# Column logits of a soft-MoE stage: full-precision products per token tile instead of three rounded products over both, with ScalarE's logit copies reordered

**Trace summary.** The page is one execution under the profiler, slowest core; times in us unless marked ns, Lnnn a source line. Parts: engine busy times, 40 slices in busy tenths (PEclk is TensorE's granted clock), DMA queues, the critical chain, the costliest instruction groups (busy, mean ns, idle before and its releaser), DMA issues.

```text
span 163.1 us, 4059 instructions; the slowest of 8 cores (161.9 to 163.1 us)
## 1 busy us (share of the span) xinstructions
PE 154.4 (95%) x1573; PEld 135.0 (83%) x1573; DVE 97.3 (60%) x226; ACT 109.6 (67%) x341; POOL 84.9 (52%) x76
## 2 busy tenths in 40 slices
PE   7899999999999999988889999989999999999993
PEld 7779777777778767565788899989999999999992
DVE  4385966269468958998737859366343252414352
ACT  3088777999647749695218972999966868685700
POOL 4269445984826605574330008960858567393800
PEclk9999999999999999999999999999999999999999
DMA  4999999920000009999991000000699994000001
GB/s 80 222 294 295 318 299 303 286 97 0 4 0 0 6 4 277 276 278 320 304 301 56 0 0 4 0 0 0 205 287 291 330 272 168 0 4 0 0 0 64
DMA packets 13986, 23.02 MB, mean 141 GB/s; under 512 B 784, under 2 KB 11024, under 8 KB 13840
## 3 DMA queue, kind: packets, MB, share of 16 engines
q1 hardware_dynamic: 13968, 22.77, 46.5%
HBM read 22.51 MB, written 0.26 MB: 140 GB/s over the span
## 4 chain that ended last, share of the span: by engine, by line
PE 65%; DVE 11%; ACT 11%; DMA 3%; issue 3%; DVEq 2%; POOL 2%; SPq 1%; POOLq 0%
PE banks L1570 13%; PE banks L114 9%; PE banks L115 8%; PE banks L116 8%; PE banks L1242 6%; PE banks L1303 4%; DMA queries<-in_queries 3%; DVE neg_max L864 3%; ACT col_prob L720 3%; PE banks L1167 2%; PE banks L1200 2%; PE banks L1332 2%; DVE w_split_hi L1083 1%; ACT row_exp L742 1%; ACT log L726 1%
## 5 line engine op out<-in xcount | busy, mean ns | idle before, releaser
L391 POOL TENSOR_TENSOR prob<-prob,rsum 128x512 f32<-128x512 f32 (+2 forms) x24 | 23.9, 1002 | 18.2 <-DVE rsum L871 14.0
L573 ACT ACTIVATE prob<-banks,neg_max 128x256 f32<-128x256 f32 (+1 forms) x64 | 26.1, 429 | 6.4 <-DVE neg_max L864 5.9
L503 POOL TENSOR_TENSOR w_split_lo<-early_w,w_split_hi 128x2048 fp32r<-128x2048 f32 x4 | 19.1, 4787 | 19.1 <-DVE w_split_hi L1083 13.9
L1089 DVE TENSOR_TENSOR hid_lo<-banks,hid_hi 128x512 fp32r<-128x512 f32 x16 | 11.1, 692 | 24.7 <-ACT hid_hi L780 24.7
L503 POOL TENSOR_TENSOR w_split_lo<-late_w,w_split_hi 128x2048 fp32r<-128x2048 f32 x4 | 18.4, 4588 | 13.2 <-ACT w_split_hi L785 13.2
L775 ACT ACTIVATE banks<-banks,lasting 128x128 f32<-128x128 f32 x64 | 17.9, 345 | 3.0 <-PE banks L1570 2.7
L114 PE MATMUL banks<-w_split_hi,hid_hi 128*128 128x256 f32 x64 | 18.7, 292 | 0.5 <-DVE hid_lo L1089 0.5
L116 PE MATMUL banks<-w_split_lo,hid_hi 128*128 128x256 f32 x64 | 18.1, 283 | 0.0
L115 PE MATMUL banks<-w_split_hi,hid_lo 128*128 128x256 f32 x64 | 18.1, 283 | 0.0
L864 DVE TENSOR_REDUCE neg_max<-banks 128x2 f32<-128x512 f32 (+1 forms) x24 | 15.5, 672 | 3.5 <-PE banks L1242 2.9
L1570 PE MATMUL banks<-inp,early_w 128*128 128x128 f32 x128 | 14.9, 275 | 0.0
(11 more groups left out here) (172 smaller groups left out, 397.5 us busy)
## 6 DMA issues: line engine op xcount, KB each, us to landing
early_w<-in_w SPq DMA_DIRECT2D x8, 1024.0 KB, 13.2
late_w<-in_w SPq DMA_DIRECT2D x8, 1024.0 KB, 15.3
slot_emb<-in_slot_embeds SPq DMA_DIRECT2D x1, 1024.0 KB, 13.5
b<-in_b SPq DMA_DIRECT2D x1, 1024.0 KB, 7.3
cross_kv<-in_cross_kv SPq DMA_DIRECT2D x1, 641.0 KB, 8.8
cross_q<-in_cross_q SPq DMA_DIRECT2D x1, 641.0 KB, 10.9
values<-in_values SPq DMA_DIRECT2D x1, 384.0 KB, 6.6
out<-in_out SPq DMA_DIRECT2D x1, 384.0 KB, 9.0
```

The lines of the kernel that those rows point to most:

```text
L391: nc.gpsimd.tensor_tensor(rows, rows, along(rsum[:, g % ROWS, own], "p (s a) -> p s a", (P, own.stop - own.start, size), a=1), ALU.mult).t ...
L503: nc.gpsimd.tensor_tensor(part.lo[:], w2_of(e), part[:].hi_value(), ALU.subtract).then_inc(w2_lo, 1)
L573: m = nc.scalar.activation(prob[:, r, s * size:(s + 1) * size], score_bank(g)[:, s * size:(s + 1) * size], ACT.Exp, bias=neg_max[:, r, s:s ...
```

**Old kernel.**

| what | value |
|---|---|
| time, median of 3 (lowest, highest) | 164.88 us (164.65, 164.94) |
| the profiled execution: its own time | 164.87 us |
| its span, slowest core | 163.1 us |
| granted TensorE clock, every core | 1.000 |
| busy share: PE, PEld, DVE, ACT, POOL | 95%, 83%, 60%, 67%, 52% |
| chain that ended last, by engine | PE 65%, DVE 11%, ACT 11% |
| its share in the expert products (L1570, L114, L115, L116) | 13%, 9%, 8%, 8% |

**Computes.**

```python
x = x + attn(layernorm(x)); x = x + xattn(layernorm(x), ctx_1024)      # x: 8 x 256 x 256
# then x = x + ffn(layernorm(x)):
xn = rmsnorm(x, norm_gamma)
sn = rmsnorm(slot_embeds, slot_norm_gamma)                             # 8 experts x 128 slots x 256
logits = jnp.einsum('bnd,esd->bnes', xn, sn)
dispatch = jax.nn.softmax(logits, axis=1)                              # over tokens
combine = jax.nn.softmax(logits.reshape(b, n, e * s), axis=-1)         # over experts and slots
slots = jnp.einsum('bnd,bnes->besd', xn, dispatch)
h = gelu(jnp.einsum('besd,edh->besh', slots, w1) + b1)
eo = jnp.einsum('besh,ehd->besd', h, w2) + b2
out = jnp.einsum('bmd,bnm->bnd', eo.reshape(b, e * s, DIM), combine)
```

**Change tried.**

- slot_t and xt3 are plain float32 tiles. ScalarE writes each whole; VectorE's subtractions (split_slots, split_xt3) are gone, and so are TensorE's waits for them. A memory pointer keeps the later tiles where they were.
- The column logits are float32 products, one token tile (128 columns) at a time: the first tile of pairs 0 to 2 comes before the transposes of the second token tile, that of pair 3 behind them, and then the second tile of all four pairs.
- The filler products between the two transposes go from 11 to 2, the 3 behind the second transposes go, and 2 and 4 stand around the first transposes of the dispatch.
- ScalarE copies the logits of pairs 0 and 1 behind the third exponentials and the rounding of dispatch 2, those of pairs 2 and 3 behind the rounding of dispatch 3.
- VectorE rounds the second expert's w2 (round_weights(1)) behind the two row maxima.

The diff, with only the lists of semaphore names left out:

```diff
@@ -159,7 +159,8 @@
     prob = keep.sb("prob", [P, ROWS, 2 * S])
     ctx_t = keep.sb("ctx_t", [P, C, S])
     slot_t_at = keep.at
-    slot_t = keep.halves("slot_t", [P, C, E * SLOTS])
+    slot_t = keep.sb("slot_t", [P, C, E * SLOTS])
+    keep.at = slot_t_at + 2 * HK * D * 4
     early_w1, early_w2 = keep.sb("early_w1", [P, EARLY, C, HID]), keep.sb("early_w2", [P, EARLY, HK, D])
@@ -218,7 +219,7 @@
     square = third.sb("square", [P, D])
     routed_at = third.at
     xl, xn3 = third.sb("xl", [P, T, D]), third.sb("xn3", [P, T, D])
-    xt3 = third.halves("xt3", [P, C, S])
+    xt3 = third.sb("xt3", [P, C, S])
     raw_max, col_max, col_sum, col_inv = (third.sb(n, [P, EP, 2]) for n in ("raw_max", "col_max", "col_sum", "col_inv"))
     row_max, comb_sum, comb_inv = (third.sb(n, [P, T]) for n in ("row_max", "comb_sum", "comb_inv"))
@@ -600,10 +601,10 @@
                 act.wait_ge(ctx_psum, 2 * T - 1 + C)
                 nc.scalar.copy(xn3_split.hi[:, t, :], xn3[:, t, :]).then_inc(xn3_hi, 1)
 
-            def split_xt3(t):
+            def copy_xt3(t):
                 act.wait_ge(xt3_psum, t + 1)
                 cols = slice(t * P, (t + 1) * P)
-                nc.scalar.copy(xt3.hi[:, :, cols], bank[6 + t][:, :D].rearrange("p (c n) -> p c n", c=C)).then_inc(xt3_hi, 1)
+                nc.scalar.copy(xt3[:, :, cols], bank[6 + t][:, :D].rearrange("p (c n) -> p c n", c=C)).then_inc(xt3_ready, 1)
 
             def copy_prob(g):
                 act.wait_ge(pt_psum, g + 1)
@@ -618,15 +619,15 @@
                     act.wait_ge(slot_sq, e)
                 nc.scalar.activation(square[:], slot_emb[:, e, :], ACT.Square, accum_out=slot_ss[:, e:e + 1]).then_inc(slot_sq, 1)
 
-            def round_slots(j):
+            def scale_slots(j):
 
                 act.wait_ge(slot_psum, j + 1)
                 if j == 0:
                     act.wait_ge(gamma_scaled, 2)
                 for c in range(C):
-                    m = nc.scalar.activation(slot_t.hi[:, c, j * 2 * SLOTS:(j + 1) * 2 * SLOTS], slot_bank(j)[:, c * 2 * SLOTS:(c + 1) * 2 * SLOTS],
+                    m = nc.scalar.activation(slot_t[:, c, j * 2 * SLOTS:(j + 1) * 2 * SLOTS], slot_bank(j)[:, c * 2 * SLOTS:(c + 1) * 2 * SLOTS],
                                              ACT.Copy, scale=slot_gamma[:, c:c + 1])
-                m.then_inc(slot_hi, 1)
+                m.then_inc(slot_ready, 1)
 
             def scale_gammas():
@@ -668,7 +669,7 @@
             slot_squares(1)
             exponentials(6)
             exponentials(7)
-            round_slots(0)
+            scale_slots(0)
             slot_squares(2)
             slot_squares(3)
             slot_squares(4)
@@ -680,15 +681,15 @@
             exponentials(10)
             exponentials(11)
             copy_ctx()
-            round_slots(1)
+            scale_slots(1)
             exponentials(12)
             exponentials(13)
             exponentials(14)
             copy_prob(11)
             exponentials(15)
-            round_slots(2)
+            scale_slots(2)
             copy_prob(13)
-            round_slots(3)
+            scale_slots(3)
             copy_prob(15)
             act.wait_ge(xq_in, DMA)
             nc.scalar.mul(xbq_scaled[:], xbq, SCALE).then_inc(bias_scaled, 1)
@@ -706,7 +707,7 @@
             copy_last_ctx(0)
             copy_last_ctx(1)
             for t in range(T):
-                split_xt3(t)
+                copy_xt3(t)
                 split_xn3(t)
@@ -743,19 +744,19 @@
                                      accum_out=comb_sum[:, t:t + 1]).then_inc(row_exp_ready, 1)
 
             col_exponentials(0)
-            copy_logits(0)
             col_exponentials(1)
-            copy_logits(1)
             split_dispatch(0)
             col_exponentials(2)
             split_dispatch(1)
             col_exponentials(3)
+            copy_logits(0)
             copy_inputs(0)
             split_dispatch(2)
+            copy_logits(1)
+            split_dispatch(3)
             copy_logits(2)
             copy_logits(3)
             copy_inputs(1)
-            split_dispatch(3)
             row_exponentials(0)
             copy_inputs(2)
             row_exponentials(1)
@@ -924,24 +925,11 @@
                     dve.wait_ge(q2_psum, C + c + 1)
                     nc.vector.tensor_scalar(qt2[:, c, P:], query_bank(1, c), SCALE, xbq_scaled[:, c:c + 1], ALU.mult, ALU.add).then_inc(q2_ready_dve, 1)
 
-            def split_xt3(t):
-                cols = slice(t * P, (t + 1) * P)
-                dve.wait_ge(xt3_hi, t + 1)
-                nc.vector.tensor_tensor(xt3.lo[:, :, cols], bank[6 + t][:, :D].rearrange("p (c n) -> p c n", c=C), xt3[:, :, cols].hi_value(), ALU.subtract).then_inc(xt3_lo, 1)
-
             def invert_slots():
                 dve.wait_ge(slot_root, 2)
                 nc.vector.tensor_scalar(slot_clamped[:], slot_norm[:], 1e-12, None, ALU.max)
                 dve.drain()
                 nc.vector.reciprocal(slot_inv[:], slot_clamped[:]).then_inc(slot_inverse, 1)
-
-            def split_slots(j):
-                dve.wait_ge(slot_hi, j + 1)
-                for c in range(C):
-                    part = slot_t[:, c, j * 2 * SLOTS:(j + 1) * 2 * SLOTS]
-                    m = nc.vector.scalar_tensor_tensor(part.lo, slot_bank(j)[:, c * 2 * SLOTS:(c + 1) * 2 * SLOTS], slot_gamma[:, c:c + 1], part.hi_value(),
-                                                       ALU.mult, ALU.subtract)
-                m.then_inc(slot_lo, 1)
 
             values()
             mask_by_head()
@@ -967,7 +955,6 @@
             copy_prob(4)
             inverse(6)
             inverse(7)
-            split_slots(0)
             maximum(8)
             copy_prob(5)
             maximum(9)
@@ -981,7 +968,6 @@
             invert_slots()
             inverse(10)
             inverse(11)
-            split_slots(1)
             maximum(12)
             maximum(13)
             copy_prob(8)
@@ -997,10 +983,8 @@
             copy_prob(12)
             inverse(15)
             layer_norm(xn2, 1, 0).then_inc(xn_ready, 1)
-            split_slots(2)
             copy_prob(14)
             copy_xt2(0)
-            split_slots(3)
             copy_ctx(0, 1)
             maximum(16)
             maximum(17)
@@ -1038,9 +1022,7 @@
             residual(1, 1)
             statistics(2, 1)
             centred(1)
-            split_xt3(0)
             routed(1)
-            split_xt3(1)
 
 
             def col_maximum(j):
@@ -1115,9 +1097,9 @@
 
             dve.wait_ge(col_psum, EP)
             round_weights(0)
-            round_weights(1)
             row_maximum(0)
             row_maximum(1)
+            round_weights(1)
 
 
             split_combine(0)
@@ -1311,7 +1293,7 @@
 
                 if layer == 0:
                     if t == 0:
-                        pe.wait_ge(slot_lo, 1)
+                        pe.wait_ge(slot_ready, 1)
                     copied_probs(PAIRS // T * t + PAIRS // T // parts * (part + 1))
                 else:
                     copied_probs(PAIRS + STEPS2 // T * t + STEPS2 // T // C * (c + 1))
@@ -1344,7 +1326,7 @@
                 if (layer or t) and 0 in features:
                     pe.wait_ge(x_ready, layer * T + t)
                 if layer == t == 0:
-                    pe.wait_ge(slot_lo, 2)
+                    pe.wait_ge(slot_ready, 2)
                 if (layer, t) == (0, 1):
                     pe.wait_ge(q2_ready, C)
                 if (layer, t) == (1, 0):
@@ -1456,9 +1438,9 @@
             contexts(0, 1, 1, 1, 2)
             pe.wait_ge(q2_ready, C)
             pe.wait_ge(k_spread, QUAD)
-            pe.wait_ge(slot_lo, 3)
+            pe.wait_ge(slot_ready, 3)
             scores(16)
-            pe.wait_ge(slot_lo, 4)
+            pe.wait_ge(slot_ready, 4)
             scores(17)
             projection(0, 1)
             scores(18)
@@ -1488,26 +1470,14 @@
             contexts(1, 1, 0)
             contexts(1, 1, 1)
             projection(1, 1)
-            routed_t(0)
-            keep_warm(11, bank[7])
-            routed_t(1)
-            keep_warm(3, bank[1])
-
-
-            def col_logits(j):
+            def col_logits(j, t):
 
                 for s in range(2):
-                    e, to = 2 * j + s, bank[j][:, s * S:(s + 1) * S]
-                    slots = slot_t[:, :, e * SLOTS:(e + 1) * SLOTS]
-
+                    e, to = 2 * j + s, bank[j][:, s * S + t * P:s * S + (t + 1) * P]
                     for c in range(C):
-                        nc.tensor.matmul(to, slots.hi[:, c], xt3.hi[:, c], start=(c == 0), stop=False)
-                        nc.tensor.matmul(to, slots.lo[:, c], xt3.hi[:, c], start=False, stop=False)
-                    if (j, s) == (0, 0):
-                        pe.wait_ge(xt3_lo, T)
-                    for c in range(C):
-                        m = nc.tensor.matmul(to, slots.hi[:, c], xt3.lo[:, c], start=False, stop=(c == C - 1))
-                m.then_inc(col_psum, 1)
```

(29 more changed lines are left out.)

**Estimate beforehand.** The prediction took the start of the first expert's outputs as the bound, with TensorE full behind it. With hid_lo no longer the last wait, outputs start 0.3 to 0.5 us earlier, giving 164.5 us, range 163.9 to 165.2.

**Effect.** About level: a run takes 0.38% less time than it did.

The changed kernel takes 164.2 us (median) against 164.88 us: ratio 0.9962, 95% interval 0.9946 to 0.9977. The profiled execution's span is 162.2 us on its slowest core (before 163.1 us); TensorE's granted clock stays at 0.998 to 1.000, so the clock plays no part.

What follows compares the result with a forecast made beforehand.

Steps and rivals of the forecast that it cites:

- What counts is when the first outputs start, and hid_lo stops being the last wait: At the first expert's outputs: TensorE, idle 0.47 us for VectorE's hid_lo, no longer waits; outputs start 0.3 to 0.5 us earlier.
- No engine is full from 82 to 109 us: From the logits to the first outputs: dependent work passes from TensorE through VectorE and ScalarE and back.
- The row maxima no longer wait for the second weight rounding: On VectorE: the second rounding, 1.2 of 2.35 us, no longer stands ahead of the row maxima.
- Two logit copies out of the way move the dispatch chain up by about 1 us: On ScalarE: without two copies, 0.8 us, ahead of the first dispatch rounding, the chain moves up about 1 us.
- The last logit copy makes TensorE's row logits 0.1 us later: At the row logits: all four copies done near 97.0 us, so their transposes start at 97.0 instead of 96.84.
- One tile of one pair costs 0.9 us: Column logits on TensorE: four float32 products cost 0.9 us; three tiles in the gap delay the second transposes about 0.2 us.
- The mis-sized term: TensorE's queue ahead of the first outputs: free at about 108.9 us before, 109.0 to 109.2 us after.
- The splits taken from VectorE during the attention give nothing: In the attention: removing VectorE's splits gains nothing, since TensorE is nearly full there.
- The end that was named for the other side: Slower case: ScalarE's denser work brings the last logit copy to 98 us, TensorE's queue moves 1.1 us, time 165.5 us.

**Why the prediction was right.**

The forecast was 164.5 us (163.9 to 165.2), faster as the likeliest; measured were 164.2 us and a ratio of 0.9962 (0.9946 to 0.9977).

The main cause: before the change TensorE waited, ahead of the first expert's outputs, for VectorE's rest of that expert's hidden layer (hid_lo, the part that the rounding to fp32r leaves over), and behind that point it is full almost to the end (busy for all of the 40 us from 110 to 150 us). The change brings the end of hid_lo to 0.48 us ahead of TensorE's queue, and the wait is gone: from the start of the second expert's hidden products to the first outputs it takes 3.49 us instead of 4.21 us. Up to there TensorE's queue is 0.1 us later than before. From the transposes of the first tile's normalised tokens ("the first transposes" below) to the third expert's hidden products, the stage takes 32.56 us instead of 33.19 us, 0.63 us less, on a median core.

Point by point:

- **What counts is when the first outputs start, and hid_lo stops being the last wait.** Right, and shown by three kernels: VectorE's later rounding of the second expert's weights alone (stage 32.44 us, time 164.07 us), the change without it (32.56 us, 164.16 us), and ScalarE's reordered logit copies alone (32.88 us, 164.66 us). Each removes the same wait, so the gain belongs to no single edit. The time can't be shared out among them, as they are substitutes.
- **No engine is full from 82 to 109 us.** Wrong for TensorE in its second half: on the slowest core of the kernel before it is busy for 4.00 of every 4 us from 94 to 106 us, and between 91.27 us and the wait for hid_lo it shows no idle time. So whatever moved the row logits would have moved the outputs, once the wait was gone.
- **The row maxima no longer wait for the second weight rounding, 1.2 us.** Right where it stands alone (the row maxima start 19.08 us behind the first transposes instead of 20.24), but worth nothing in this change: with and without it the stage is 32.56 us. The rest of the change had already brought the last dispatch rest 1.3 us forward, and beyond that hid_lo is set by TensorE: VectorE's two passes over the transposed combine weights wait for TensorE's transposes, and hid_lo follows them. In every kernel without the wait, hid_lo ends 0.48 or 0.49 us ahead of the outputs.
- **Two logit copies out of the way move the dispatch chain up by about 1 us, and hid_lo some 1 us.** Right: the last dispatch rest (disp_lo) starts 16.08 us behind the first transposes instead of 17.37, and hid_lo ends at 29.13 us instead of 30.16. ScalarE's reorder alone brings 0.96 us for the dispatch rest (16.41), the float32 products alone 0.14 us (17.23). The products alone left the wait (0.44 us of idle time on core 0), and the time within its error of the kernel before (164.79 us, ratio 0.9985, 0.9964 to 1.0007).
- **The last logit copy makes TensorE's row logits 0.1 us later** (97.0 us against 96.84, so 0.16 us). Measured 0.05 us, and 0.12 us by the first hidden products. The two halves of the change meet here: with the old split products the reordered copies cost 0.38 us, as the fourth pair's maximum starts 11.32 us behind the first transposes (slowest core) against 10.99 us.
- **One tile of one pair costs 0.9 us, and three fit in the gap, at 0.2 us for the second transposes.** Right in kind: the three took 2.94 us (24 records), and the other five 4.63 us (40 records); the second tile's transposes started 3.68 us behind the first instead of 3.39, 0.29 us later. The first pair's maximum still came 0.14 us earlier. With the same products all behind the second transposes, and the fillers and the first dispatch transposes where they were before, the kernel took 165.4 us, 0.3% more than before, and the stage 33.86 us.
- **The mis-sized term: when TensorE's queue is free.** The forecast put it at 108.9 us before and 109.0 to 109.2 us with the change, so that the outputs would start 0.3 to 0.5 us earlier; they start 0.60 us earlier (29.62 against 30.22 us behind the first transposes). Both terms were a little off. The queue moved by 0.1 us, the least that was allowed for, and before the change it was free at 108.82 us. That can be read only from the kernels without the wait: there the outputs follow the start of the second expert's hidden products (105.33 us before) by 3.49 us. The idle time of 0.47 us is counted from the modelled end of the last product (105.33 + 3.74 = 109.07 us), 0.25 us later, so the wait cost 0.47 + 0.25 = 0.72 us. The Trainium skill (TensorE: Matmul & The Clock Gate, "⑤ NX overlap") says that the drain of one matmul overlaps the fill of the next, so that an isolated one costs more than one in a stream. The trace agrees: a record of the output products is 0.28 us long by its modelled end, and the next starts 0.12 us behind its start.
- **The splits taken from VectorE during the attention give nothing.** Wrong by 0.16 us. The four kernels without the splits take 71.72 to 71.74 us from the kernel's first query product to the first transposes, the three with them 71.87 to 71.89 us. TensorE is nearly full there, but in the chain of waits one place shrinks by this amount: the eight records of the second layer's queries take 0.89 us of the chain instead of 1.05 us. Before, VectorE's copy of their input (xt) started at 56.08 us, behind a split; now it starts at 55.64 us, 0.31 us earlier by the distance from each core's first query product (7.41 and 7.28 us). That this copy is what the products waited for is read from the order of the program and from the rows, where they started 0.11 us behind its end before; no run took it alone.

The sum then is 0.63 us in the stage and 0.16 us ahead of it, against 0.68 us between the medians and an interval of 0.38 to 0.89 us. So the forecast time came out near the measured one with the wait taken too small and the attention taken as nothing. The end that was named for the other side, a last logit copy so late that TensorE's queue moves by 1.1 us, did not occur in the change; it did occur with the products all behind the second transposes, where the queue moved by 1.35 us.

**What to carry to other kernels.**

Find the point behind which one engine is full, and ask only what starts it; a gain ahead of it counts up to the slack of the second-latest arrival, here 0.72 us less 0.1 us. Try the cheapest edit that removes the last wait alone before a larger one: one moved line on VectorE gave a stage of 32.44 us, and the whole change 32.56 us. Then look at what the change has made the last wait: here the row logits now idle 0.30 us for ScalarE's last logit copy, and with the float32 products alone they started at 17.38 us instead of 17.57. The float32 products with VectorE's moved line, and ScalarE's old order, would by my estimate give a stage of 32.3 us (17.38, and 14.94 us from the row logits on, as with VectorE's line alone); no run took it. A costlier product can be had for next to nothing where it stands in a wait; with the products outside of it (and the dispatch transposes and fillers back in their old places) the stage was 1.30 us longer.

**What the runs showed of the hardware.**

A wait of TensorE costs more than its idle note: 0.47 us noted, 0.72 us of start-to-start time, since the last record's modelled end lies 0.25 us behind the point at which the next product could have started.

A float32 product of 128 columns takes two records 0.11 us apart, 0.22 us in all (16 products in 3.57 us of the chain), against 0.12 us for an fp32r product of 256 columns. At the full granted clock, 2.4 GHz, these 0.223 us (3.57 / 16) are 536 cycles, 4.2 a column. The Trainium skill (FP8 and Floating Point Precision, "TensorE Precision Notes") names four passes for true FP32. The trace agrees with its 4.2 cycles a column. For one pair and both tiles that makes 1.79 us of float32 against 1.44 us for the three split products, so full precision here was not cheaper on TensorE. What it had for it was the place, one tile at a time inside a wait, and that it took the splits off VectorE.
